# A graph and expert-mixture kernel: the one-hot matrices of its gather loop made by four single-input operations instead of one, and the low halves of weights made in four pieces

**Trace summary.** One profiled execution on the slowest core, in us unless ns is written; L12 is line 12 of the kernel. 1 busy time (PEld: TensorE's weight loads), 2 busy tenths in 40 slices (PEclk: granted clock), 3 DMA queues, 4 the chain that ended last, 5 costly groups with the idle time before them and its releaser, 6 DMA issues.

```text
span 905.4 us, 15122 instructions
## 1 busy us (share of the span) xinstructions
PE 541.3 (60%) x4348; PEld 435.3 (48%) x4348; DVE 537.1 (59%) x1386; ACT 291.5 (32%) x688; POOL 633.6 (70%) x657
## 2 busy tenths in 40 slices
PE   0034565565565664646556556632789999999720
PEld 0022443444343443434434444421689999998610
DVE  7622356666556666564554554468577777777296
ACT  5311111112211121100110000010188999988621
POOL 6377777777777777777777777505757777776265
PEclk9995566656666667576676677555799999999965
DMA  8544555566555555544444444310133223222897
GB/s 192 166 151 147 156 166 178 166 185 186 178 176 172 169 174 168 155 130 122 128 128 128 122 127 127 108 30 22 35 87 93 91 90 93 72 88 65 190 228 115
DMA packets 65021, 120.09 MB, mean 133 GB/s; under 512 B 11645, under 2 KB 39469, under 8 KB 64970
## 3 DMA queue, kind: packets, MB, share of 16 engines
q0 software_dynamic: 29088, 72.17, 28.4%
q1 hardware_dynamic: 35734, 46.86, 18.4%
q10 hardware_dynamic: 148, 0.43, 0.2%
HBM read 100.21 MB, written 21.19 MB: 134 GB/s over the span
## 4 chain that ended last, share of the span: by engine, by line
POOL 45%; PE 23%; issue 15%; DMA 8%; DVE 7%; SPq 1%; ACT 0%; DVEq 0%; ACTq 0%; POOLq 0%
POOL arena L629 42%; PE PS L1018 9%; PE PS L1030 9%; DMA arena<-h_tab,arena 4%; PE PS L1006 1%; DMA W<-z_tab 1%; DMA arena<-xh_tab,tok_of 1%; PE PS L995 1%; PE PS L898 1%; DMA W<-in_x 1%; DVE W L1422 1%; PE PS L899 1%; POOL AGG L644 1%; DVE W L1406 1%; DMA z_tab<-arena,meta_of 1%
## 5 line engine op out<-in xcount | busy, mean ns | idle before, releaser
L629 POOL DMA_INDIRECT arena<-h_tab,arena x416 | 412.7, 992 | 138.6 <-issue 124.3
L898 PE MATMUL PS<-arena 128*128 128x257 f16 x416 | 142.4, 358 | 214.6 <-DMA arena<-h_tab,arena 214.4
L898 PEld LDWEIGHTS PS<-arena 128*128 128x128 f16 x416 | 51.2, 123 | 253.6 <-issue 183.6
L899 PE MATMUL PS<-arena 128*128 128x256 f16 x416 | 145.3, 364 | 0.0
L1190 DVE TENSOR_TENSOR AGG<-AGG,PS 128x384 f32 x52 | 28.9, 555 | 124.5 <-PE PS L905 118.9
L1018 PE MATMUL PS<-arena,AGG 128*128 128x128 f16 x1536 | 97.5, 221 | 1.6 <-DVE AGG L1366 1.6
L1149 DVE TENSOR_TENSOR arena<-iota,arena 128x512 f16<-128x512 f16 x104 | 70.2, 690 | 45.3 <-PE PS L899 37.0
L1030 PE MATMUL PS<-AGG,arena 128*128 128x256 f16 x768 | 95.8, 273 | 0.2 <-DVE arena L1377 0.2
L759 ACT ACTIVATE arena<-arena 125x256 f16<-125x256 f32 x25 | 10.4, 417 | 256.3 <-DVE arena L1219 256.3
L769 ACT ACTIVATE arena<-PS 128x257 f32<-128x257 f32 x52 | 19.8, 380 | 226.9 <-PE PS L899 226.9
L663 POOL DMA_INDIRECT z_tab<-arena,meta_of x64 | 69.7, 1090 | 31.7 <-issue 19.0
(11 more groups left out here) (208 smaller groups left out, 971.4 us busy)
## 6 DMA issues: line engine op xcount, KB each, us to landing
W<-in_L_ffn_w SPq DMA_DIRECT2D x31, 512.0 KB, 4.0
arena<-h_tab,arena POOLq DMA_INDIRECT x416, 3.0
arena<-h_tab SPq DMA_DIRECT2D x25, 125.0 KB
arena<-in_x SPq DMA_DIRECT2D x25, 125.0 KB
out<-arena SPq DMA_DIRECT2D x25, 125.0 KB
xh_tab<-arena SPq DMA_DIRECT2D x25, 125.0 KB
W<-z_tab SPq DMA_DIRECT2D x2, 1344.0 KB
W<-z_tab SPq DMA_DIRECT2D x2, 896.0 KB
```

Of the source, the lines that this page charges most:

```text
L629: g.indirect_dma_start(msg[:, s, u, 0:2 * D], None, h_tab[:, :], bass.IndirectOffsetOnAxis(ap=srcT[:, t:t + 1], axis=0)).then_inc(gathered ...
L898: t.matmul(p, oh[:, h, u, :], msg[:, s, u, D:2 * D + 1], start=first, stop=False)
L899: return t.matmul(p[:, 0:D], oh[:, h, u, :], msg[:, s, u, 0:D], start=False, stop=last)
```

**Old kernel.**

| | us |
|---|---|
| median of 3 runs (lowest, highest) | 911.88 (909.67, 912.08) |
| the profiled execution | 907.16 |
| its span, first to last instruction | 905.4 |
| busy: PE / PEld / DVE / ACT / POOL | 541.3 / 435.3 / 537.1 / 291.5 / 633.6 |

**Computes.**

```python
# 3125 nodes of 256 numbers, 53125 edges (src, dst) sorted by dst
def gnn(feat, W_self, W_neigh, b, src, dst):
    msg = feat[src]
    agg = jax.ops.segment_sum(msg, dst, num_segments=n)
    deg = jax.ops.segment_sum(ones, dst, num_segments=n)
    return feat @ W_self + (agg / max(deg, 1)) @ W_neigh + b

x = x + gnn(layernorm(x), ...)
# 16 experts 256 -> 512 -> 256, each node uses its best 2, then layernorm
x = x + ffn(layernorm(x), gate_w, gate_b, w1, b1, w2, b2, gamma, beta)
```

**Modification.**

`onehots` makes a quad's matrices with four `tensor_scalar` operations of 128 x 128: `iota16` compared with one column of `relT` as the operand per partition. The signal to TensorE hangs on the last. The low halves of the weights are made in four pieces of 256 elements each, again with the signal on the last. What waits for what is unchanged.

```diff
             def onehots(r, h, signal):
-                v.tensor_tensor(oh[:, h, :, :], iota16[:, :].unsqueeze(1).to_broadcast([P, QT, P]),
-                                relT[:, bass.ds(TPR * r + QT * h, QT)].unsqueeze(2).to_broadcast([P, QT, P]),
-                                ALU.is_equal).then_inc(signal, 1)
+                for u in range(QT):
+                    ins = v.tensor_scalar(oh[:, h, u, :], iota16[:, :], relT[:, bass.ds(TPR * r + QT * h + u, 1)], None, ALU.is_equal)
+                ins.then_inc(signal, 1)
...
                         w = W1[:, bass.ds(i, 1), :, :, :].rearrange("p e a k f -> p (e a) (k f)")
-                        v.scalar_tensor_tensor(w[:, 1, :], wstg1, WS1, w[:, 0, :], ALU.mult, ALU.subtract).then_inc(w1_lo, 1)
+                        for c in range(4):
+                            cs = slice(c * KC * F // 4, (c + 1) * KC * F // 4)
+                            ins = v.scalar_tensor_tensor(w[:, 1, cs], wstg1[:, cs], WS1, w[:, 0, cs], ALU.mult, ALU.subtract)
+                        ins.then_inc(w1_lo, 1)
```

More of the change, by code:

```diff
@@ L1263, in _ @@
                         w = W1[:, NEXP - 1, :, :, :].rearrange("p a k f -> p a (k f)")
-                        v.scalar_tensor_tensor(w[:, 1, :], wstg2, WS1, w[:, 0, :], ALU.mult, ALU.subtract).then_inc(w1_lo, 1)
+                        for c in range(4):
+                            cs = slice(c * KC * F // 4, (c + 1) * KC * F // 4)
+                            ins = v.scalar_tensor_tensor(w[:, 1, cs], wstg2[:, cs], WS1, w[:, 0, cs], ALU.mult, ALU.subtract)
+                        ins.then_inc(w1_lo, 1)
                     if own in ("block", "last"):
@@ L1274, in _ @@
                         w = W2[:, bass.ds(i, 1), :, :, :].rearrange("p e a c d -> p (e a) (c d)")
-                        v.scalar_tensor_tensor(w[:, 1, :], wstg2, WS2, w[:, 0, :], ALU.mult, ALU.subtract).then_inc(w2_lo, 1)
+                        for c in range(4):
+                            cs = slice(c * FC * D // 4, (c + 1) * FC * D // 4)
+                            ins = v.scalar_tensor_tensor(w[:, 1, cs], wstg2[:, cs], WS2, w[:, 0, cs], ALU.mult, ALU.subtract)
+                        ins.then_inc(w2_lo, 1)
                     if own and own != "last":
```

**Predicted.** POOL, issuing the gathers at L629, was taken to pace the loop. One-hots -9.7, low halves -5.6 and shifted beat +0.4 sum to -14.9 us, so 897.0 us against a median of 911.9; range 890.5 to 905.

**Outcome.** The edit saved 0.74% of the run time.

| | before | after |
|---|---|---|
| median of 5 runs (lowest, highest), us | 911.88 (909.67, 912.34) | 903.60 (902.06, 909.07) |
| the profiled execution; its span | 907.16; 905.4 | 909.07; 907.2 |
| first gather to end of last | 539.1 | 533.6 |
| span left after the last gather | 324.4 | 330.3 |

The ratio is 0.9926, with a 95% interval of 0.9903 to 0.9950: faster by 0.74%, some 7 us, where 14.9 were forecast. 903.6 lies in the range given (890.5 to 905.0), near its upper end; the size was wrong by half.

A forecast was written before the change was run, and what follows sets the result against it.

The forecast's parts named there:

- What bounds the kernel: In the gather loop, GpSimd (POOL) issuing the gathers at L629 sets the pace; a microsecond off L629 is one off the kernel.
- Term 1: One-hots beside POOL's gathers: 104 two-input operations become 416 one-input ones; stretch -10.1 + 0.4 = -9.7 us.
- Term 2: Low halves of the weights: 31 operations become 124 pieces, POOL entering after the running piece; -8.1 + 2.5 = -5.6 us.
- Term 3: POOL's starts in the loop shift, so other two-input operations may cost up to 1.9 us instead of 0.5; taken as +0.4.
- The formula at even phases: Stretch of POOL per VectorE operation of length d, if starts fall evenly over POOL's 1.25 us period: (d - 0.165)² / 2.5 us.
- right to within a factor of two: Accuracy claimed for the price per VectorE operation in the loop, an upper estimate: 11.5 against 10.1 seen, 13.8 against 8.1.
- The sum: Whole kernel: -9.7 - 5.6 + 0.4 = -14.9 us, giving 897.0 us; chance 0.81.
- The rivals: Three other outcomes: gathers in the loop land no sooner (gain 0, 911.9 us, chance 0.06), the second and the third.
- The second: Four one-hots in a row hold the ports as one train, blocking POOL at both points: +11.5 us, 923 us; chance 0.07.
- the third: The one-hot train blocks POOL only at its start, no gain from one-hots: -2.5 us, 909.4 us; chance 0.06.
- The rule that speaks against the change: One-input VectorE operations can hold POOL too, about 0.83 us into its instruction, making the new one-hots the worse kind.

**Why the prediction went wrong.**

- *What bounds the kernel*: right. POOL paces the loop; L629's 5.5 us less (412.7 to 407.2) are the loop's 5.6. In all kernels run here the loop is L629's busy time and 126.4 us.
- *Term 1, one-hots, -9.7*: right. 10.2 to 0.1 us is -10.1 us, and 0.25 where they are changed alone; 273 ns each; one-input one-hots beside POOL cost it nothing that matters.
- *Term 2, low halves, -5.6*: **this is the step that failed.** It came out at +4.2: `w1` 3.6 to 10.7, `w2` 4.5 to 1.6. The step rested on the sentence "POOL is let in between two operations that run back to back", read from one pair of 0.69 us operations. It holds for operations of that length, and for the pieces wherever what is ahead of them starts 0.34 us apart or more, as in `w2`. Behind the four one-hots, 0.16 apart, it does not: there POOL waits for the end of the whole run, up to 1.24 us. The error lay in the meeting of the two parts: the order of VectorE's instructions put the new short one-hots right ahead of the new pieces, and each part was priced as though it were alone. Where the pieces were let in, the sum was right to 2 us: 895.1 and 895.6 against 897.0.
- *Term 3, shifted beat, +0.4*: for the other operations right, 0.4 us (0.9 to 1.3). But the beat decides more than that: each part alone moved the *other* part's unchanged operations, by +5.2 us (one-hots, pieces only) and +6.5 us (low halves, one-hots only). The formula at even phases gave 11.5 and 13.8 for these two; seen were 10.2 and 8.1 before, 15.4 and 14.6 in these runs. So "right to within a factor of two" was fair for one sum, and too coarse to add terms of a few microseconds.
- *The sum*: -10.1 + 4.2 + 0.4 = -5.5 in place of -14.9.
- *The rivals*: none of them happened. The second (one-hots that block at both points, 923 us) and the third (their train blocks at its start, 909.4) had the right thought, a run held as one, at the wrong operations: four one-input one-hots don't hold POOL, what follows them does. In the changed kernel one-input operations cost POOL 0.3 us, 0.1 for the one-hots and 0.2 for two meetings with L1219. The rule that speaks against the change was thus no obstacle.
- *The Trainium skill* (SBUF — State Buffer, "SBUF: two separate sides") says that the engine which starts first holds the pair of ports that VectorE and GpSimd share for its whole instruction. Single operations agree, with surpluses of the operation's end less 0.13 us in the earlier trace rows. The held runs go beyond one instruction: up to 1.78 us, some nine pieces of 0.2.

**What to carry to other kernels.**

When a large operation that blocks another engine is cut into pieces so that the engine can get in between, look in the order of instructions at what runs right ahead of them and with what distance, and leave a short wait or a long operation there: here a stop of 0.28 us on an engine with time to spare, or another place for four instructions, was worth the 8 us by which 895.1 and 895.6 lie below 903.6 (medians of two series, in which the kernel before had 912.02 and 911.88). Price two edits in the place where they meet, not each against the old neighbours. And a loop whose instructions are tied to another engine's beat can win or lose 5 us by a shift alone, so judge such an edit by the stretch that it leaves, counted by cause, and not by the total.

**What was not expected of the hardware.**

- The held runs themselves: the length of time for which POOL is shut out depends on operations that had ended before POOL started.
- It isn't the same in every pass. In the changed kernel one run of `w1`, the fourth pass, is open:

```profile
128.47 0.74 DVE L1150 TENSOR_SCALAR arena<-iota,arena 128x128 f16<-128x128 f16 x4
129.16 1.43 DVE L1262 SCALAR_TENSOR_TENSOR W<-W 128x256 f32 x4
129.34 1.07 POOL L629 DMA_INDIRECT arena<-h_tab,arena  x1 [0.30 <-issue]
```

Here the pieces begin 0.05 us before the last one-hot's end (128.47 + 0.74 - 129.16) where the gather at 256.05 had them begin 0.09 before it, and POOL starting 0.18 later lasts 1.07, let in behind the first piece. The fourth pass is also open with two pieces, and the kernel with one-hots from PSUM is open in all of its first four. So it is in other kernels with four one-hots 0.16 or 0.20 apart right ahead. Of the gathers that start in the pieces but the last (in the changed kernel and those with two pieces, with `w2` behind one-hots, with four two-input one-hots and with `xt_low` between), 48 are held and 7 are let in, and each of the 7 has, among the starts of the one-hots and the first piece, one distance that is 0.02 to 0.08 us longer than the others of its kernel; of the 48 four have one, each time behind the first one-hot of four that are 0.16 apart. So a small slack in the run goes with letting POOL in, and the place of POOL's start in the piece doesn't explain it (152.09 and 192.20 above). That is read from kept rows, and no experiment; it doesn't cover the PSUM kernel, nor a gather in `xt_low` (279.58) that got in without such a slack.
- An operation with one input in SBUF and a per-partition operand, 128 elements in f16, takes 273 ns, and four of them 0.74: they start 0.16 apart. With two inputs four take 0.89 us, 0.20 apart, and stretch POOL by 1.8 us in 29 gathers themselves.
